# The adapters' inner product in two halves, B's first tiles gathered ahead, and B rounded before Silu

**Trace summary.** The page is one execution under the profiler, slowest core; times in us unless marked ns, Lnnn a source line. Parts: engine busy times, 40 slices in busy tenths (PEclk is TensorE's granted clock), DMA queues, the critical chain, the costliest instruction groups (busy, mean ns, idle before and its releaser), DMA issues.

```text
span 1788.7 us, 28456 instructions
## 1 busy us (share of the span) xinstructions
PE 1758.2 (98%) x8360; PEld 1473.9 (82%) x8360; DVE 1503.0 (84%) x2952; ACT 646.4 (36%) x807; POOL 155.6 (9%) x292
## 2 busy tenths in 40 slices
PE   6899999999999999999999999999999999999999
PEld 5788888888888888888888888888888888888887
DVE  5788988988899888987998988987999898896554
ACT  4433334224433334224433343224433343222321
POOL 4000000110000000010000001011000001000000
PEclk9899999999999999999999999999999999999999
DMA  7655544554655544554555545455554445445553
GB/s 212 194 172 179 163 137 130 178 173 130 188 178 171 158 149 145 166 165 145 186 172 174 162 128 171 154 164 147 160 154 144 143 131 176 152 144 192 188 188 101
DMA packets 161520, 288.87 MB, mean 161 GB/s; under 512 B 17938, under 2 KB 99490, under 8 KB 161074
## 3 DMA queue, kind: packets, MB, share of 16 engines
q1 hardware_dynamic: 149010, 256.96, 44.9%
q0 software_dynamic: 12448, 31.33, 7.4%
HBM read 266.91 MB, written 44.11 MB: 174 GB/s over the span
## 4 chain that ended last, share of the span: by engine, by line
PE 89%; DVE 5%; DMA 3%; issue 1%; ACT 1%; SPq 1%; DVEq 0%; ACTq 0%; POOLq 0%
PE gate_ps L1098 8%; PE gate_ps L1099 8%; PE gate_ps L1100 8%; PE up_ps L1098 8%; PE up_ps L1100 8%; PE up_ps L1099 8%; PE t_wide L1098 6%; PE t_wide L1100 6%; PE t_wide L1099 6%; PE out_ps L1098 6%; PE out_ps L1100 6%; PE out_ps L1099 6%; PE t_wide L1212 2%; PE gate_ps L1128 2%; PE up_ps L1128 2%; DMA w_raw<-w_in 1%
## 5 line engine op out<-in xcount | busy, mean ns | idle before, releaser
L558 ACT ACTIVATE w_hi<-w_raw 128x1024 fp32r<-128x1024 f32 x320 | 341.9, 1068 | 839.5 <-PE up_ps L1100 240.6
L751 DVE TENSOR_TENSOR w_lo<-w_raw,w_hi 128x1024 fp32r<-128x1024 f32 x300 | 366.7, 1222 | 133.5 <-ACT w_hi L558 129.9
L864 DVE COPY_PREDICATED room<-q_mask,code_ps 128x256 f32<-128x256 uint8 (+1 forms) x840 | 362.0, 479 | 2.9
L1098 PE MATMUL gate_ps<-x_both,w_hi 128*128 128x512 f32 (+1 forms) x712 | 283.4, 398 | 8.8 <-DVE x_both L758 8.8
L1100 PE MATMUL gate_ps<-x_both,w_lo 128*128 128x512 f32 (+1 forms) x712 | 279.6, 393 | 0.0
L1099 PE MATMUL gate_ps<-x_both,w_hi 128*128 128x512 f32 (+1 forms) x712 | 279.5, 392 | 0.0
L858 DVE TENSOR_SCALAR q_mask<-room,thr 128x256 uint8<-128x256 f32 (+1 forms) x840 | 272.8, 365 | 0.7
L1098 PE MATMUL up_ps<-x_both,w_hi 128*128 128x512 f32 x672 | 262.3, 390 | 0.4 <-DVE w_lo L751 0.4
L1100 PE MATMUL up_ps<-x_both,w_lo 128*128 128x512 f32 x672 | 261.8, 390 | 0.0
L1099 PE MATMUL up_ps<-x_both,w_hi 128*128 128x512 f32 x672 | 261.8, 390 | 0.0
L1098 PEld LDWEIGHTS gate_ps<-x_both,w_hi 128*128 128x128 f32 x712 | 135.4, 190 | 35.5 <-DVE x_both L758 9.4
(11 more groups left out here) (159 smaller groups left out, 2453.2 us busy)
## 6 DMA issues: line engine op xcount, KB each, us to landing
w_raw<-w_in SPq DMA_DIRECT2D x268, 512.0 KB, 3.8
b_raw<-bgu_gathered SPq DMA_DIRECT2D x261, 128.0 KB, 2.6
w_raw<-weff_scratch SPq DMA_DIRECT2D x32, 512.0 KB, 4.2
bgu_gathered<-bgu_in SPq DMA_DIRECT2D x32, 352.0 KB
x_scratch<-x POOLq DMA_DIRECT2D x32, 256.0 KB, 4.0
out<-x SPq DMA_DIRECT2D x31, 256.0 KB, 2.0
ad_gathered<-ad_in SPq DMA_DIRECT2D x32, 192.0 KB
w_raw<-ad_gathered SPq DMA_DIRECT2D x12, 512.0 KB, 3.5
```

The costliest lines, as they stand in the source:

```text
L558: return nc.scalar.activation(dst, src, ACT.Copy)
L751: done = nc.vector.tensor_tensor(by_tile(w_lo, c % SLOTS), raw_by_tile(c, last), f32(by_tile(w_hi, c % SLOTS)), ALU.subtract)
L864: add(lambda: nc.vector.copy_predicated(target, q_mask[:, 2 * (i % 3) + chain, 0:width], code_of.to_broadcast([P, width])), after=0, befor ...
L1098: mm(out_ap, w_hi_ap, m_hi, start=start, stop=False)
```

**Starting point.**

| What | Value |
| --- | --- |
| median of three runs | 1788.95 us (1788.12 to 1789.63) |
| the profiled execution, its time | 1790.32 us |
| the profiled execution, its span | 1788.7 us |
| granted TensorE clock, mean | 0.995 |
| TensorE matmuls busy | 1758.2 us (98%) |
| VectorE busy | 1503.0 us (84%) |
| ScalarE busy | 646.4 us (36%) |
| DMA, mean | 161 GB/s |

**Task.**

```python
def lora_add(base, inp, A, B):            # one adapter per sequence
    Ab = A[layer_idx][lora_indices]       # rank 16, chosen among 16 adapters
    Bb = B[layer_idx][lora_indices]
    t = jnp.einsum('bri,bni->bnr', Ab, inp)
    return base + jnp.einsum('bor,bnr->bno', Bb, t) * SCALE      # SCALE = 0.5
gate = lora_add(x @ W_gate.T, x, A_gate, B_gate)     # x: 32 sequences of 64 tokens, H = 1024, F = 2752
up = lora_add(x @ W_up.T, x, A_up, B_up)
act = silu(gate) * up
x1 = x + lora_add(act @ W_down.T, act, A_down, B_down)
# second layer: w_eff from a 32-entry codebook quantizer on (weight + lora_B @ lora_A * 0.5)
out = x1 + x1 @ w_eff.T
```

**Modification.** Three things are moved.

- t of gate and up is made in two halves, each of two pairs of adapters (256 tokens), and each as soon as its unit of A is done. ScalarE rounds the unmasked sum with the mask as the activation's scale (once for each of the pair's two adapters), where it had rounded VectorE's masked product. Unit 5 is rounded after t, where it was before.
- In the first group B's tiles 1 to 3 of all eight adapters are gathered first, under a semaphore of their own, then tile 1 is loaded, and then the remaining 18 tiles are gathered. SyncE's order of loads is shifted by two units to match (loops start at unit 8, not 6).
- In each pair B's next tile is rounded and split before Silu and the product, not after. Unit 7 is rounded after the first pair's Silu. The first piece's small rounding and the reciprocal of the scale stand before the second unit of A.

```diff
+EARLY = 4
             for b in range(BG):
                 if b == BG // 2:
                     load_unit(5, 0, w_in[5 - U_P, :, :])
-                gather_b(0, b // 4, b % 4, first[b])
+                gather_b(0, b // 4, b % 4, first[b], slice(1, EARLY), b_early_gathered)
+            load_unit(6, 0, w_in[6 - U_P, :, :])
...
+            wait(b_early_gathered, 16 * BG)
+            load_b(1, b_source(0, 1), 2 * P)
+            for b in range(BG):
+                if b == BG // 2:
+                    load_unit(7, 0, w_in[7 - U_P, :, :])
+                gather_b(0, b // 4, b % 4, first[b], slice(EARLY, FT), b_rest_gathered)
...
-                wait(b_gathered, (g + 1) * (16 * BG))
                 with loop(sp, 2) as i:
                     for k in range(16):
-                        if k % 4 == 0:
-
+                        load_unit(8 + k, half + i * 8,
+                                  w_in[bass.ds(i * 16 + (8 + k - U_P), 1), :, :].rearrange("a p n -> (a p) n"))
+                        if k % 2 == 0:
+                            q = i * 8 + (2 + k // 2)
+                            if k == 4:
+                                wait(b_rest_gathered, 16 * BG)
+                            load_b(g * LN_B + q,
...
# ScalarE
-            def place_gu(g):
+            def place_gu(g, s):
+                copy(by_pair(t_lower_rows, s), wide(NARROW, s)[:, :, 0, :]).then_inc(t_lower, 1)
+                act.wait_ge(t_summed, 8 * g + 3 * s + 3)
+                for m in range(2):
+                    nc.scalar.activation(by_token(t_rounded, s, m), by_token(t_rest, s, m), ACT.Copy,
+                                         scale=mask_gu[0:NARROW, BG // 2 + m:BG // 2 + m + 1]).then_inc(t_rounded_s, 1)
+                act.wait_ge(t_rounded_s, 5 * g + 2 * s + 2)
                 for c in range(2):
                     for m in range(2):
+                        last = copy(t_gu[32 * c:32 * c + 32, m, 2 * s:2 * s + 2, :],
+                                    f32(by_pair(t_rounded[32 * m:32 * m + 32, :], s)))
...
                 round_b(g * LN_B, 2 * P)
-                done(U_UP0)
+                for s in range(2):
+                    done(U_A + s)
+                    place_gu(g, s)
                 round_unit(5, half)
-                done(U_A + 1)
-                place_gu(g)
                 round_unit(6, half)
-                round_unit(7, half)
                 paired(0)
                 round_b(g * LN_B + 1, 2 * P)
                 silu_pair(g * FT, 0)
                 round_act(g * FT, 0, act_hi[:, 0:1, :])
+                round_unit(7, half)
...
                             paired(q)
+                            round_b(g * LN_B + q + 1, 2 * P)
                             silu_pair(g * FT + q, 1 + k // 2)
-                            round_b(g * LN_B + q + 1, 2 * P)
...
# VectorE
+            def place_gu(g, s):
+                cols = slice(s * HALF_TG, (s + 1) * HALF_TG)
+                t, parts = by_pair(t_masked[0:NARROW, :], s), wide(0, s)
+                nc.vector.tensor_copy(t, parts[:, :, 1, :]).then_inc(t_summed, 1)
...
-                done(U_A + 1)
-                place_gu(g)
+                for s in range(2):
+                    done(U_A + s)
+                    place_gu(g, s)
                 split_unit(5, base + 5)
                 split_unit(6, base + 6)
-                split_unit(7, base + 7)
                 split_b(g * LN_B + 1, 2 * P)
                 product(g * FT, 0)
                 split_act(g * FT, 0, slice(0, 1))
+                split_unit(7, base + 7)
...
                             q = i * 4 + (1 + k // 2)
+                            split_b(g * LN_B + q + 1, 2 * P)
                             product(g * FT + q, 1 + k // 2)
-                            split_b(g * LN_B + q + 1, 2 * P)
```

More of the change, by code:

```diff
@@ L160, in build @@
         b_first_loaded = sem("b_first_loaded")
+        b_early_gathered, b_rest_gathered = sem("b_early_gathered"), sem("b_rest_gathered")
         b_loaded, q_loaded, q_ab_loaded = sem("b_loaded"), sem("q_loaded"), sem("q_ab_loaded")
@@ L207, in a_parts, with by_pair, by_token, wide @@
                     yield (hi.rearrange("p k (m c) -> p k m c", m=2), lo.rearrange("p k (m c) -> p k m c", m=2), raw)
+        t_rest, t_lower_rows = gated[0:NARROW, 0, :], gated[0:NARROW, 1, :]
+        def by_pair(t, s):
+            return t[:, s * HALF_TG:(s + 1) * HALF_TG].rearrange("r (s n) -> r s n", s=2)
+        def by_token(t, s, m):
+            return t[0:NARROW, s * HALF_TG:(s + 1) * HALF_TG].rearrange("r (s m n) -> r s m n", s=2, n=SEQ)[:, :, m, :]
+        def wide(row, s):
+            return t_wide[row:row + NARROW, s * TG:(s + 1) * TG].rearrange("r (s w n) -> r s w n", s=2, w=2)
         def raw_by_tile(c, last):
@@ L261, in gather_a, with gather_b @@
                              agu_in[one, :, :, :].rearrange("a p m n -> (a p) m n")).then_inc(a_gathered, 16)
-            def gather_b(g, s, b, one):
+            def gather_b(g, s, b, one, part=slice(0, FT), gathered=b_gathered):
                 rows, pair = slice(b % 2 * RANK, b % 2 * RANK + RANK), bass.ds(s * 2 + b // 2, 1)
-                sp.dma_start(bgu_g[bass.ds(g, 1), :, rows, pair, :].rearrange("a t k c n -> (a t) (k c) n"),
-                             bgu_in[one, :, :, :].rearrange("a t k n -> (a t) k n")).then_inc(b_gathered, 16)
+                sp.dma_start(bgu_g[bass.ds(g, 1), part, rows, pair, :].rearrange("a t k c n -> (a t) (k c) n"),
+                             bgu_in[one, part, :, :].rearrange("a t k n -> (a t) k n")).then_inc(gathered, 16)
             def gather_d(g, s, b, one):
@@ L315, in before @@
                 def before(c):
-                    if 7 <= c <= 5 + 2 * NT and c % 2 == 1:
+                    if 41 <= c <= 5 + 2 * NT and c % 2 == 1:
                         q = (c - 5) // 2
@@ L348, in unit @@
                         load_unit(c, half, w_in[c - U_FFN - U_P, :, :])
-                wait(b_gathered, (g + 1) * (16 * BG))
                 with loop(sp, 2) as i:
                     for k in range(16):
-                        if k % 4 == 0:
+                        load_unit(8 + k, half + i * 8,
[5 more added lines that the diff above has]
+                            load_b(g * LN_B + q,
+                                   bgu_g[bass.ds(g, 1), bass.ds(q, 1), :, :, :].rearrange("a t r c n -> (a t r) c n"), 2 * P)
+                        if k % 4 == 1:
                             gather_d(g, i, k // 4, adapter(g, i * 4 + k // 4))
-                        if k % 4 == 2 and not last:
+                        if k % 4 == 3 and not last:
                             one = adapter(g + 1, i * 4 + k // 4)
@@ L360, in ffn @@
                             gather_b(g + 1, i, k // 4, one)
[L361 to L366, removed]
                 wait(d_gathered, (g + 1) * (2 * 16 * BG))
-                for c in range(38, U_FFN):
+                for c in range(40, U_FFN):
                     unit(c)
@@ L378, in ffn @@
                 if not last:
-                    wait(b_gathered, (g + 2) * (16 * BG))
+                    wait(b_gathered, (g + 1) * (16 * BG))
                     load_b((g + 1) * LN_B, b_source(g + 1, 0), 2 * P)
@@ L382, in ffn @@
                     unit(U_FFN + 5)
+                    unit(U_FFN + 6)
+                    load_b((g + 1) * LN_B + 1, b_source(g + 1, 1), 2 * P)
+                    unit(U_FFN + 7)
             def wait_w_eff(o):
@@ L591, in place_gu, with place_d @@
                 for c in range(2):
                     for m in range(2):
-                        last = copy(t_gu[32 * c:32 * c + 32, m, :, :],
-                                    f32(t_rounded[32 * m:32 * m + 32, :]).rearrange("r (s n) -> r s n", s=NPAIR))
+                        last = copy(t_gu[32 * c:32 * c + 32, m, 2 * s:2 * s + 2, :],
+                                    f32(by_pair(t_rounded[32 * m:32 * m + 32, :], s)))
                 last.then_inc(t_hi_placed, 1)
[L597 to L606, removed]
+            def place_d(g):
+                act.wait_ge(t_masked_s, 3 * g + 3)
+                copy(t_rounded[0:NARROW, :], t_masked[0:NARROW, :]).then_inc(t_rounded_s, 1)
+                act.wait_ge(t_rounded_s, 5 * g + 5)
+                for c in range(2):
+                    for p in range(2):
+                        source = t_rounded[32 * p:32 * p + 32, :].rearrange("r (s p n) -> r s p n", s=2, p=2)[:, :, p, :]
+                        last = copy(d_dst(slice(32 * c, 32 * c + 32), 0, p), f32(source))
@@ L629, in _ @@
             copy(w_hi[:, U_UP0, :], w_raw[:, U_UP0, :]).then_inc(w_rounded, 1)
-            for c in range(U_A, SLOTS):
-                round_unit(c, 0)
+            round_unit(U_A, 0)
             round_ab(0, PIECES[0][1], q_b_first)
+            round_unit(U_A + 1, 0)
             def ffn(g, last):
@@ L683, in ffn @@
                 done(47)
-                place_t(2 * g + 1, NARROW, 1, d_dst)
+                place_d(g)
```

(61 more changed lines are left out.)

**Outcome.** The edit cost 0.84% of the run time.

| | Kernel before | Changed kernel |
| --- | --- | --- |
| median | 1789.09 us (4 runs, 1788.12 to 1789.63) | 1804.97 us (4 runs, 1800.65 to 1807.69) |
| ratio, 95% interval | | 1.0084 (1.0071 to 1.0097) |
| profiled execution, time and span | 1790.32 us, 1788.7 us | 1802.93 us, 1801.3 us |
| TensorE matmuls busy | 1758.2 us | 1761.9 us |
| VectorE busy | 1503.0 us | 1504.4 us |

The account below looks back on a forecast made before the run. TensorE, busy 98% of the span, was taken to set the pace, so only its waits and the low clock could give: 3.2 + 6.0 + 4 + 3 - 3 = 13 us, hence 1776 us, between 1770 and 1783.

Parts of the forecast that it names:

- The small waits: TensorE's short waits outside the first group's two long ones, 2.5 us for t and 3.2 for B: perhaps 3 of 5.7 us back.
- The rival that I named: ScalarE, at B before Silu, frees gate banks late: 0.3 us in each of 88 pairs, about 1802 us; chance of slower 0.03.
- the wait for B's tile 1: TensorE's 6.0 us wait in the first group, for all tiles of eight adapters to be gathered: all 6.0 us go.
- the lower clock: Matmuls after the first group's gaps took 0.63 us each against 0.39: 4 us of this counted back.
- late units 7 and 8: The remaining 18 tiles, gathered later, hold up units 7 and 8 behind them; a way to end slower, chance 0.03.
- t in halves: In the first group t is complete about 37.8 us into the run: of TensorE's 4.5 us wait about 3.2 go.
- The new wait for unit 5: Unit 5, rounded and split after t, costs near 0.8 us of new wait in each of four groups, 3 in all.

**Why the prediction was wrong.**

The measured outcome is slower by 0.84% (1804.97 against 1789.09 us); forecast was 1776 us and a gain of 13 us. The main cause is the new order on VectorE, with B's split ahead of the product instead of behind it. It leaves VectorE idle for 0.88 us in each of 80 pairs (70.3 us in all), where it waits for ScalarE's rounding of the product. That is nearly all the slack that VectorE had: over 210 us of the first group it had waited 16.1 us for weights that come at TensorE's pace, and the new idle time took 15.9 us there. It falls behind, and TensorE waits for the last tile of B at the end of each group's gate and up stage, 13.7 us in all against 1.9 us before; behind the two longest of these waits its clock fell, which cost about 4.4 us more. With VectorE's one line put back and everything else of the change kept, the kernel took 1789.77 us, against 1790.03 us for the kernel before beside it. With the whole change kept and half the columns of the quantizer's masked copies left out, which freed VectorE for about 14 of each 210 us, it took 1782.98 us, and no wait was left at a group's end. ScalarE's order, which rounds B ahead of Silu, is not the cause.

Point by point:

- **The small waits were to give back 3 of their 5.7 us, of which 3.2 us were waits for B: the step that failed.** It took the earlier rounding and splitting of B to be free: the sum has no term for what B's new place costs VectorE, and gives no reason for that. The waits for B at the groups' ends were 2.3, 5.1, 4.5 and 1.8 us, 13.7 in all, where they had been 0.4 to 0.6 us each. The other small waits did go: the 2.5 us for t, and 1.3 us for B at the second pair of the later groups. I had asked which engine would see B sooner and not what B's split had been doing where it stood: it covered the way of the activation from the product over ScalarE's rounding (0.63 us) and back. The profile of the kernel before gave the warning: VectorE busy 84% of the whole span, but 8 to 9 tenths in nearly every slice of the first layer, and 189.6 of 210 us between 75 and 285 us. The Trainium skill, page "TensorE: Matmul & The Clock Gate", section "Architectural detail: the array is 16× 32×32, not 1× 128×128", says that ScalarE and VectorE run their queues strictly in order; the trace agrees: VectorE stood still for 0.91 us with the quantizer's steps next behind the waiting split, and did none of them.
- **The rival that I named had the right sign and the wrong engine.** It had ScalarE free the gate banks (the buffers in which gate is summed) late in every pair, 0.3 us in each, and ended at about 1802 us, with a chance of 0.03 for slower. That 1802 lies near the measured 1804.97 us is luck: TensorE had no wait for a gate bank in the changed kernel. With VectorE's order put back and ScalarE's new order kept, VectorE waited 11.6 us for Silu, and the time was that of the kernel before (ratio 1.0001).
- **All 6.0 us of the wait for B's tile 1 were to go, and 4 us of the lower clock with them: wrong.** The wait at the second pair went, and 7.0 us came at the third, with the clock at 0.50 over 65 to 70 us. No 4 us of clock came back: about as much low clock as before stood behind the new gap, and more came behind the waits at the ends of the second and third groups. The remaining 18 tiles of B were gathered while units 8 and 9 were loaded, with DMA at a share of 0.85 over 50 to 60 us. ScalarE waited 6.67 us for the load of unit 8 and 1.22 us for that of unit 9, and B's tile stood behind both; on VectorE it stood behind the quantizer's first steps as well. The reading of the kernel before had missed the same thing: there B's tile 1 was not held by its gathering alone, for ScalarE first waited 7.38 and 2.46 us for units 6 and 7, loaded after the gathering, and rounded the tile, which had landed by 50.7 us, only at 52.86 us. Of the 13.2 us that t, this wait and the clock were to give (3.2 + 6.0 + 4), 1.63 us were left at the sixth pair (with 0.9 us for unit 5 taken off). The prediction named late units 7 and 8 as a way to lose, but gave slower a chance of 0.03; unit 7 was late too, and TensorE waited 0.39 us for it. With all of B's tiles gathered at once as before, and t in halves, the wait at the second pair was 8.25 us.
- **t in halves: right, with some luck in the size.** TensorE could use t 37.8 us into the run, as forecast, and the waits for t fell from 7.0 to 1.0 us. Of the first group's 4.5 us, 3.5 went here, where 3.2 were forecast. With B's rounding and split both back in their old places only 2.0 of them went, though t was there at about the same time (37.95 us): TensorE came free at 35.45 us there and at 36.83 us in the changed kernel.
- **The new wait for unit 5: right.** About 0.8 us in each group was forecast, and 0.9 us was measured in each. It takes back all that t gives in the later groups, where t had cost 0.8 to 0.9 us. The Trainium skill, page "Perfetto Trace Analysis", section "Optimizing Scalar/DVE Operations", says that breaking up instructions may let work be done sooner where ScalarE and VectorE aren't saturated but cause bubbles (idle gaps) on other engines. The trace agrees for t itself, but what stood behind t came just as much later.

What stays open: why the lag at a group's end is 5.1 and 4.5 us in the second and third groups and only 2.3 and 1.8 us in the first and last. No run put ScalarE's order back while VectorE's new one stayed, so whether that order makes the loss larger or smaller is not shown. That the traffic of the gathering delays units 8 and 9 is read from the trace (the four loads of units issued from 44 to 61 us took 3.2 to 8.6 us to land, with a median of 6.7 us; in the kernel before the five issued in that stretch took 3.3 to 5.3 us, and the median over the span is 3.8 us); no run took that traffic away.

**What to carry to other kernels.**

Before an operation is moved forward in an engine's program, look at what it covers where it stands: between two steps of a round trip over another engine it is free, and ahead of both it costs the whole trip. Whether that matters is read from the kind of the engine's waits in the stage, not from its busy share over the span: an engine that waits for its input at the bottleneck's pace has slack, and the sum of these waits (16.1 us in 210 here) is the most that a new idle time may take. It is a bound and not a safe allowance: here 15.9 us were taken, and TensorE already waited 2.3 us at the end of that stage. A wait on TensorE can also cost more than its length, where the clock falls behind it: the four of 13.7 us here cost some 18 us. When a transfer is moved away from one wait, ask which loads stand behind it in its new place; here a gap of 6.0 us moved by one pair and came back as 7.0 us.

**What the runs showed that I had not expected.**

An engine at 90% busy became the pace-maker through 0.88 us of idle time in each pair of 11.8 us, with the same 413 instructions in 210 us: 189.0 us busy plus 17.4 us of listed waits make 206.4 of 210 us, and the 3.6 us left stand under no wait, about as in the kernel before. And the time at which the first group reaches its sixth pair hardly depends on how the gathering is ordered (104.79 us with the old order, 104.43 to 105.19 us with the new one), though the waits on the way there differ in place and length.
